# Graph network on one core: operands of the attention passes moved to PSUM, sums through three banks, a small copy moved to ScalarE

### Which function is being tuned?

```python
# layer 0 (4 heads of 32); x_l, x_r are products of x
e = leaky_relu(x_l[src] + x_r[dst], 0.2)
logits = einsum('ehc,hc->eh', e, att)
p = exp(logits - segment_max(logits, dst)[dst])
out = segment_sum(x_l[src] * (p / segment_sum(p, dst)[dst])[:, :, None], dst)

# layer 2 (8 heads of 16)
att = sum(Q[row] * K[col], axis=-1)
alpha = segment_softmax(att, row)
out = segment_sum(V[col] * alpha[:, :, None], row)
```

### Which lines change?

The end maxima of a group are copied into their table by ScalarE, not DVE. The result of the forward scan lies in a PSUM bank, and the backward scan reads it there. The value product reads the weights from the PSUM tile that TensorE's transpose wrote, not from the copy in SBUF; ScalarE still makes that copy, since the weights are also summed, and the product still waits for it. So the next transpose of weights waits for the value product. The sums leave through three PSUM tiles of one bank, each with two tiles of edges, in place of two of two banks, each with four: ScalarE makes two copies for each group, of half the size.

```diff
--- before.py
+++ after.py
@@ -1051,6 +1051,7 @@
 WB = 4
 RB = 6
 OB = 4
+OP = 3
 HEADS = 4
 
 
@@ -1080,7 +1081,6 @@
         prod = kit.sb(f"{name}_prod", [P, 2, G, heads, pw])
         att = kit.sb(f"{name}_att", [P, D]) if not dot else None
         score = kit.sb(f"{name}_score", [P, 2, hg])
-        prefix = kit.sb(f"{name}_prefix", [hg, 2, P])
         top = kit.sb(f"{name}_top", [hg, 2, P])
         diff = kit.sb(f"{name}_diff", [hg, 2, P])
         weight = kit.sb(f"{name}_weight", [hg, 2, P])
@@ -1091,13 +1091,14 @@
         ps_z = [kit.ps(f"{name}_ps_z{i}", [P, G, D]) for i in range(2)]
         ps_s = kit.ps(f"{name}_ps_s", [hg, P])
         ps_p = kit.ps(f"{name}_ps_p", [P, G, heads])
-        ps_o = [kit.ps(f"{name}_ps_o{i}", [P, 2, 512]) for i in range(2)]
+        ps_o = [kit.ps(f"{name}_ps_o{i}", [P, 2 * w]) for i in range(OP)]
+        prefix = kit.ps(f"{name}_ps_prefix", [hg, 2, P])
         (sel_t_done, z_done, flat_done, att_done, prod_done, score_done, score_ps, prefix_done, top_done, diff_done, exp_done,
-         weight_ps, weight_done, val_done, sums_ps, sums_done, masks, bounds) = (
+         weight_ps, weight_done, val_done, sums_ps, sums_done, masks, bounds, edge_done) = (
             kit.sem(f"{name}_{n}") for n in
             ("sel_t_done", "z_done", "flat_done", "att_done", "prod_done", "score_done", "score_ps", "prefix_done", "top_done",
              "diff_done", "exp_done", "weight_ps", "weight_done", "val_done", "sums_ps", "sums_done", "masks",
-             "bounds"))
+             "bounds", "edge_done"))
         landed, landed_before = c.pool_dma, list(c.pool_count)
         win_in = [kit.sem(f"{name}_win_in{i}") for i in range(WB)]
         row_in, run_in = ([kit.sem(f"{name}_{n}{i}") for i in range(RB)] for n in ("row_in", "run_in"))
@@ -1133,7 +1134,7 @@
                 if 0 <= k - 3 < GROUPS:
                     j = k - 3
                     pe.wait_ge(exp_done, j + 1)
-                    wait_count(pe, weight_done, j)
+                    wait_count(pe, val_done, j)
                     pe.transpose(ps_p.rearrange("p g h -> p (g h)"), weight[:, j % 2], c.ident[0:hg, 0:hg])\
                       .then_inc(weight_ps, 1)
                 if k < GROUPS:
@@ -1151,11 +1152,13 @@
                 if 0 <= k - 4 < GROUPS:
                     j = k - 4
                     pe.wait_ge(val_done, j + 1)
-                    wait_count(pe, sums_done, j - 1)
-                    for g in range(G):
-                        mm = pe.matmul(ps_o[j % 2][:, g // 2, g % 2 * w:(g % 2 + 1) * w], sel[:, j % 3, g],
-                                       val[:, j % 2, g], start=True, stop=True)
-                    mm.then_inc(sums_ps, 1)
+                    for h in range(2):
+                        m = 2 * j + h
+                        wait_count(pe, sums_done, m - OP + 1)
+                        for i in range(2):
+                            mm = pe.matmul(ps_o[m % OP][:, i * w:(i + 1) * w], sel[:, j % 3, 2 * h + i],
+                                           val[:, j % 2, 2 * h + i], start=True, stop=True)
+                        mm.then_inc(sums_ps, 1)
 
         @block.scalar
         def _(act):
@@ -1171,7 +1174,7 @@
                     fetch_row(k + RB - 2)
                 if 0 <= k - 5 < GROUPS:
                     j = k - 5
-                    act.wait_ge(sums_done, j + 1)
+                    act.wait_ge(sums_done, 2 * j + 2)
                     act.dma_start(part_rows(c, w, j), sums[:, j % OB]).then_inc(stored[j % OB], 16)
                 if 0 <= k - 1 < GROUPS and not dot:
                     j = k - 1
@@ -1184,19 +1187,22 @@
                 if 0 <= k - 3 < GROUPS:
                     j = k - 3
                     act.wait_ge(weight_ps, j + 1)
-                    wait_count(act, sums_ps, j - 1)
+                    wait_count(act, sums_ps, 2 * j - 2)
                     act.activation(val[:, j % 2, :, D:w], ps_p, ACT.Copy).then_inc(weight_done, 1)
                 if 0 <= k - 4 < GROUPS:
                     j = k - 4
-                    act.wait_ge(sums_ps, j + 1)
                     wait_count(act, stored[j % OB], 16 * (j // OB))
-                    act.activation(sums[:, j % OB].rearrange("p (i g) w -> p i (g w)", i=2),
-                                   ps_o[j % 2][:, :, 0:2 * w], ACT.Copy).then_inc(sums_done, 1)
+                    for h in range(2):
+                        m = 2 * j + h
+                        act.wait_ge(sums_ps, m + 1)
+                        act.activation(sums[:, j % OB, 2 * h:2 * h + 2].rearrange("p g w -> p (g w)"), ps_o[m % OP],
+                                       ACT.Copy).then_inc(sums_done, 1)
                 if 0 <= k - 2 < GROUPS:
                     j = k - 2
                     act.wait_ge(diff_done, j + 1)
                     wait_count(act, weight_ps, j - 1)
                     act.activation(weight[:, j % 2], diff[:, j % 2], ACT.Exp).then_inc(exp_done, 1)
+                    act.activation(c.edge_top[0:hg, j], top[:, j % 2, 0::P - 1], ACT.Copy).then_inc(edge_done, 1)
 
         @block.vector
         def _(dve):
@@ -1235,11 +1241,12 @@
                 if 0 <= k - 2 < GROUPS:
                     j = k - 2
                     dve.wait_ge(prefix_done, j + 1)
+                    wait_count(dve, edge_done, j - 1)
                     dve.tensor_tensor_scan(top[:, j % 2, ::-1], run[:, j % RB, P:2 * P][:, ::-1], prefix[:, j % 2, ::-1], -BIG,
                                            ALU.add, ALU.max).then_inc(top_done, 1)
                 if 0 <= k - 3 < GROUPS:
                     j = k - 3
-                    wait_count(dve, sums_ps, j - 2)
+                    wait_count(dve, sums_ps, 2 * j - 4)
                     for g in range(G):
                         dve.tensor_single_scalar(sel[:, j % 3, g], c.iota16[:, 0:P],
                                                  slot[:, j * G + g:j * G + g + 1], ALU.is_equal)
@@ -1253,7 +1260,7 @@
                     dve.wait_ge(weight_done, j + 1)
                     dve.tensor_tensor(val[:, j % 2, :, 0:D].rearrange("p g (h d) -> p g h d", h=heads),
                                       rows[:, j % RING, :, v0:v0 + D].rearrange("p g (h d) -> p g h d", h=heads),
-                                      replicate(val[:, j % 2, :, D:w], 3, width), ALU.mult).then_inc(val_done, 1)
+                                      replicate(ps_p, 3, width), ALU.mult).then_inc(val_done, 1)
                 if 0 <= k - 1 < GROUPS:
                     j = k - 1
                     dve.wait_ge(prod_done, j + 1)
@@ -1262,9 +1269,6 @@
                     wait_count(dve, score_ps, j - 1)
                     dve.tensor_reduce(score[:, j % 2], prod[:, j % 2].rearrange("p g h d -> p (g h) d"),
                                       AX.X, ALU.add).then_inc(score_done, 1)
-                if 0 <= k - 2 < GROUPS:
-                    j = k - 2
-                    dve.tensor_copy(c.edge_top[0:hg, j], top[:, j % 2, 0::P - 1])
         c.pool_count = [n + 16 * T // RING for n in landed_before]
```

### Where does the old version spend its time?

How to read it: one execution, slowest core, us unless ns; L and a number is a source line. 1 busy time by engine, 2 the same in 40 slices (tenths; PEclk the granted TensorE clock), 3 DMA queues, 4 the chain that set the end, 5 groups by cost and what they waited for, 6 DMA issues and landing times. The chain is left out here.

```text
span 7766.4 us, 113158 instructions
## 1 busy us (share of the span) xinstructions
PE 4769.5 (61%) x32954; PEld 3897.0 (50%) x32954; DVE 4456.6 (57%) x16073; ACT 2013.7 (26%) x4736; POOL 5375.8 (69%) x5311
## 2 busy tenths in 40 slices
PE   4699888567666457777656665654555556444442
PEld 3466665466666456666635555543444444333332
DVE  9999999577777653333347767665444443111114
ACT  9454444112111231111121111112232223111110
POOL 0477777477777557777757777765777773777775
PEclk9999999788889755555577777767655568555555
DMA  0122221566667446666547777763555552333333
GB/s 15 32 56 54 54 53 42 141 169 174 171 169 176 101 95 134 135 135 134 128 142 221 219 213 219 215 170 90 157 155 158 155 155 74 104 105 105 104 104 80
DMA packets 1304022, 992.26 MB, mean 128 GB/s; under 512 B 287713, under 2 KB 1192995, under 8 KB 1303411
## 3 DMA queue, kind: packets, MB, share of 16 engines
q0 software_dynamic: 183088, 354.04, 18.7%
q1 hardware_dynamic: 700995, 378.73, 17.4%
q10 hardware_dynamic: 419328, 252.26, 12.0%
HBM read 615.45 MB, written 368.89 MB: 127 GB/s over the span
## 5 line engine op out<-in xcount | busy, mean ns | idle before, releaser
L1000 POOL DMA_INDIRECT l_rows<-tab,by_src x1664 | 1734.1, 1042 | 615.3 <-issue 505.4
L1000 POOL DMA_INDIRECT l_rows<-tab,by_dst x832 | 905.2, 1088 | 325.1 <-issue 253.4
L1000 POOL DMA_INDIRECT l3a_rows<-tab,by_dst x832 | 803.9, 966 | 296.3 <-issue 252.9
L1000 POOL DMA_INDIRECT l3b_rows<-tab,by_dst x832 | 793.3, 953 | 294.2 <-issue 252.6
L802 POOL DMA_INDIRECT sorted_dst<-pay,place_i x783 | 792.5, 1012 | 275.3 <-issue 237.8
L1147 PE MATMUL l_ps_z<-l_win,l_sel_t 128*128 128x128 f32 x3328 | 731.0, 345 | 233.5 <-DMA l_rows<-tab,by_dst 206.8
L1453 PE MATMUL l3b_ps_o<-l3b_rows,l3b_sel 128*128 128x128 f32 x1664 | 425.8, 438 | 630.7 <-DMA l3b_rows<-tab,by_dst 630.7
L1147 PEld LDWEIGHTS l_ps_z<-l_win,l_sel_t 128*128 128x128 f32 x3328 | 587.8, 243 | 258.4 <-issue 219.1
L1453 PEld LDWEIGHTS l3b_ps_o<-l3b_rows,l3b_sel 128*128 128x128 f32 x1664 | 370.6, 328 | 686.2 <-issue 682.4
L1453 PE MATMUL l3a_ps_o<-l3a_rows,l3a_sel 128*128 128x128 f32 x1664 | 402.4, 418 | 484.6 <-DMA l3a_rows<-tab,by_dst 484.6
L1480 DVE TENSOR_SCALAR l3b_sel<-iota,by_dst 128x128 f32<-128x128 f16 x832 | 185.1, 300 | 860.0 <-PE l3b_ps_o L1453 856.6
(11 more groups left out here) (428 smaller groups left out, 12043.7 us busy)
## 6 DMA issues: line engine op xcount, KB each, us to landing
parts<-l_sums ACTq DMA_DIRECT2D x416, 264.0 KB
l_win<-win SPq DMA_DIRECT2D x1664, 64.0 KB
parts<-l3a_sums SPq DMA_DIRECT2D x208, 512.0 KB, 3.0
l_row<-slot_rows ACTq DMA_DIRECT2D x624, 128.0 KB, 3.1
parts<-l_sums ACTq DMA_DIRECT2D x208, 272.0 KB, 4.2
parts<-l3b_sums SPq DMA_DIRECT2D x208, 256.0 KB, 2.3
low_bc<-lo_rows SPq DMA_DIRECT2D x194, 256.0 KB
l_rows<-tab,by_src POOLq DMA_INDIRECT x1664
```

The lines of the kernel that those rows point to most:

```text
L1000: pool.indirect_dma_start(rows[:, q, g, :], None, table, bass.IndirectOffsetOnAxis(ap=index[:, k * G + g:k * G + g + 1], axis=0))\
```

### What were the times without the change?

| | |
|---|---|
| median time, 3 runs | 7767.31 us |
| time of the profiled execution | 7768.17 us |
| its span | 7766.4 us |
| mean granted TensorE clock | 0.712 of full |
| first attention pass | about 1450 to 2640 us |
| second attention pass | about 4020 to 5210 us |
| busy share, 2000 to 2100 us (first pass) | PE 66%, DVE 75%, ACT 20%, POOL 78%, DMA 72% |
| busy share, 4300 to 4400 us (second pass) | PE 64%, DVE 71%, ACT 18%, POOL 79%, DMA 75% |

### What did the forecast say?

GpSimd's gathers were taken to pace both attention passes; at 0.96 us per gather they save 106 us in the first and 137 us in the second, 243 us, less about 20 us, giving 7545 us, range 7500 to 7650.

### What happened to the run time?

Change in run time: -2.2%.

The changed kernel takes 7592.02 us (median of 8 runs, 7582.81 to 7599.42), the kernel before 7765.71 us beside it (8 runs, 7754.4 to 7783.31). The ratio is 0.9776, with a 95% interval of 0.9765 to 0.9787: 174 us less. The span of the profiled execution fell from 7766.4 to 7592.8 us, by 173.6 us.

What follows compares the result with a forecast made beforehand.

Steps and rivals of the forecast that it cites:

- GpSimd paces both passes, so the sum is that of the gathers: Both attention passes: GpSimd's gathers follow one another without waits, so all gather time saved, 243 us, lies on the path.
- The product's two SBUF inputs hold up the gather: Attention passes: DVE's value product holds an SBUF port GpSimd needs; its PSUM input ends this, size only within the 243 us.
- The copy of the end maxima holds up the gather: Attention passes: DVE's tiny copy then holds the port too; moving it off DVE ends this, size only within the 243 us.
- The backward scan is a third collision: Backward scan on DVE: a further collision with the gathers that the change removes, with no size of its own.
- A further 20 us taken off for what remains: Both attention passes: about 20 us off the 243 us for remaining collisions and DMA engines with less room.
- Slower through ScalarE's longer queue: Loop TensorE, ScalarE, DVE: two evictions and a copy lengthen each of 416 groups by 0.2 us, to 7850 us; slower: 0.03.

### Why the time fell by 174 us, and where the prediction was right and wrong

**The main cause.** The value product of the attention passes, a DVE multiplication over 128 partitions and 512 elements, had both its inputs in SBUF. In 392 of the 416 groups of the kernel before, a gather ended 1.50 us after the product's start, up to 2.51 us after its own, where a gather otherwise takes 0.95 us. GpSimd, which waits for nobody, sets the pace of both passes. With the weights read from PSUM the product runs as long as before (0.67 us) but no longer holds the gathers: in the changed kernel none of them ends at that distance (within 0.03 us). The kernel before with this operand alone changed took 7609.68 us beside 7764.19 us, 155 us of the 174; the changed kernel with this operand alone put back took 7743.66 us, where it had taken 7592.02 us. These runs show that the place of the operand is what counts. They do not show whether any operand in SBUF would do the same, or whether it matters that the weights lay in the tile that the product writes; the backward scan, with two SBUF inputs over 16 or 32 partitions, cost at most some 12 us.

**GpSimd paces both passes, so the sum is that of the gathers: right.** Gather time fell by 173.4 us and the span by 173.6 us, with the idle time ahead of the gathers unchanged. The same held in the variants: the product put back raised gather time by 147.8 us (to 2613.7 from 2465.9 us) and the span by 150.5 us.

**The product's two SBUF inputs hold up the gather: right, and it carried 155 of the 174 us.** The prediction saw a hold by the product and then another by the copy; the product alone sets the whole of it, and the gather ends 0.83 us behind the product's end. The page "SBUF — State Buffer" of the Trainium skill, section "SBUF: two separate sides", says that a DVE instruction with two SBUF inputs contends with a GpSimd instruction that reads SBUF. The trace agrees: the gathers read their indices from SBUF, and with the product put back one of them was stretched to 2.32 us. The same section says that in a probe a product of this kind did not stall a DMA, and infers that GpSimd's descriptor generation needs the write interface of the shared pair only. These gathers are DMAs that GpSimd issues and they were stretched, so the finding of that probe does not carry over to them, and the measurement decides. Which access of the gather is held was not tested.

**The copy of the end maxima holds up the gather: wrong.** With the copy alone put back on DVE the kernel took 7599.56 us, 8 us over the changed kernel and with an interval that covers it. The copy ends beside the long gathers because it is held up too: its median was 269 ns in the kernel before and 146 ns once the product no longer had two SBUF inputs. In 44 groups of the kernel before it took 0.15 us and ended 0.14 us before a gather that still ended 1.50 us after the product's start. The step took an operation that ended at the same time as a gather for the one that released it. A fixed distance to the start of the product, found in 327 of 1348 gathers, was the sign to look for.

**The backward scan is a third collision: the size was never given, and is small.** With the forward scan's result back in SBUF the gathers took 11.5 us more and the kernel 7607.61 us, with an interval that overlaps the changed kernel's.

**A further 20 us taken off for what remains: the mis-sized term.** The sum, 243 us less 20, gave 7545 us; the time is 7592 us, 47 us more and inside the range of 7500 to 7650 us. The gathers of the first pass gave 91.0 of the 106 us that were reckoned, those by source 82.4 of 137 us: 70 us were left where 20 had been taken off. Gathers that were reckoned at 0.96 us stayed at 0.98 us in the first attention pass and at 1.02 us in the second. With DVE's f16 to f32 comparisons that make the 0/1 matrices left out, the gathers of both attention passes fell to 0.95 us and the kernel to 7513.59 us. So these comparisons account for 74 us of gather time that the prediction had mostly counted as won. An allowance for the DMA engines was not needed: with the matrices left out they moved 247 GB/s at an 84% busy share and the gathers were at their shortest.

**Slower through ScalarE's longer queue: did not happen.** ScalarE's waits for the sums still came to 248.4 us in 400 us. The kernel before with the sums through three banks and the split evictions alone was 31 us faster rather than slower, with gathers 31.3 us shorter in sum: 105 of its products, against 38, began so long before a gather that it lost under 0.15 us. Why the rearranged loop starts them there was not settled.

### What carries over to other kernels?

Where GpSimd's indirect gathers set the pace, look at the longest of them and at which DVE operation's start, not end, they keep a fixed distance to; an operation that merely ends beside them may be a fellow victim. Giving a large two-input DVE operation one input in PSUM, where the data lies there anyway, cost nothing here (the product took 0.67 us either way) and can free the gathers. Reckon what is left from the remaining DVE operations over all partitions, the comparisons too, before taking the shortest gather seen as the new mean.

### What did the runs show of the hardware that was not expected?

- A gather caught by a two-input product is not held for the rest of the product but ends 0.83 us behind its end, nearly the 0.95 us of a whole gather, even if the product began when 0.7 us of the gather had passed. A 0.67 us product thus added over 1.2 us (2.20 us against 0.95). Of the 40 gathers that were 0.75 to 0.85 us old when the product began, 32 got away with at most 1.25 us, and 8 took over 1.6 us. The longest took 2.51 us, with the product beginning 1.01 us after its start.
- A single-input comparison of 128 x 512 elements (f16 to f32, 0.47 us) seems to have the same effect in a weaker form. In the second attention pass of the kernel after, gathers that began 0.2 to 0.3 us after its start ended 1.30 us after its start, again 0.83 us behind its end; those that it caught halfway ended about 0.3 us behind its end. With these and the smaller comparisons left out, all gathers took 0.95 to 0.96 us; the large one was not left out alone.
